# Low half of the fp16 hidden activations: two GpSimd operations replaced by one scalar-tensor-tensor on VectorE

### What is the reference?

```python
def ternary_linear(x, W, b, threshold=THRESHOLD):
    Wq = ternarize(W, threshold)
    return jnp.einsum('bsd,hd->bsh', x, Wq) + b
...
h = ternary_linear(x, W1, b1)
h = jax.nn.gelu(h, approximate=False)
y = ternary_linear(h, W2, b2)
return fp4_activation(y)
```

### Which lines change?

One VectorE operation in place of two GpSimd operations.

`hidden_low` leaves GpSimd's body and comes into VectorE's body in eight places. One scalar-tensor-tensor computes `h * hscale - hh`, and `h` is no longer scaled in place. The semaphore between the two old operations is gone. What waits for `hh_done` and `hl_done` is as before.

```diff
-            def hidden_low(b, q):
-
-                wait_apart(pool, pool_held, hh_done, b, q + 1)
-                o = slice(2 * (q % 2), 2 * (q % 2) + 2)
-                g.tensor_scalar(h[:, o], h[:, o], hscale, 0.0, ALU.mult, ALU.add).then_inc(hs2_done.sem, 1)
-                wait(pool, hs2_done, b, q + 1)
-                g.tensor_tensor(hl[:, o], h[:, o], hh[:, o], ALU.subtract).then_inc(hl_done.sem, 1)
...
+            def hidden_low(b, q):
+
+                wait(dve, hh_done, b, q + 1)
+                o = slice(2 * (q % 2), 2 * (q % 2) + 2)
+                t.scalar_tensor_tensor(hl[:, o], h[:, o], hscale, hh[:, o], ALU.mult, ALU.subtract).then_inc(hl_done.sem, 1)
...
                 at(dt_a, b + 1, 0)
                 at(dt_a, b + 1, 1)
+                at(hidden_low, b - 1, 0)
                 at(product_out, b + 1, C_OUT, 0)
                 at(inverse_prefix, b + 1, 0)
+                at(hidden_low, b - 1, 1)
                 at(inverse_prefix, b + 1, 1)
                 at(product_out, b + 1, C_OUT, 1)
+                at(hidden_low, b - 1, 2)
                 at(running_sum, b + 1, 0)
                 at(x_quantised, b + 2)
+                at(hidden_low, b - 1, 3)
                 at(running_sum, b + 1, 1)
                 at(projected, b + 2)
                 at(mixer_out, b)
+                at(hidden_low, b - 1, 4)
                 at(conv, b + 2, 0)
+                at(hidden_low, b - 1, 5)
                 at(conv, b + 2, 1)
+                at(hidden_low, b - 1, 6)
                 at(prefix, b + 1, 0)
+                at(hidden_low, b - 1, 7)
                 at(conv_scales, b + 2)
```

More of the change, by code:

```diff
@@ L252, in build @@
         NQ = KH // 2
-        hh_done, hs2_done, hl_done, h_used = sig("hh_done", NQ), sig("hs2_done", NQ), sig("hl_done", NQ), sig("h_used", NQ - 1)
+        hh_done, hl_done, h_used = sig("hh_done", NQ), sig("hl_done", NQ), sig("h_used", NQ - 1)
         y_done, y_out, ymx_done, ym_done = sig("y_done", 2), sig("y_out", 32), sig("ymx_done", 2), sig("ym_done")
@@ L575, in body @@
                 at(dt_b, b + 1, 0)
-                at(hidden_low, b - 1, 0)
                 at(dt_b, b + 1, 1)
                 at(residual, b)
-                at(hidden_low, b - 1, 1)
-                at(hidden_low, b - 1, 2)
-                at(hidden_low, b - 1, 3)
                 at(conv, b + 2, 0)
                 at(conv, b + 2, 1)
[L584 to L587, removed]
                 at(mixer_rsqrt, b)
```

### Where does the old version spend its time?

One profiled execution on the slowest core, in us unless ns is written; L12 is line 12 of the kernel. 1 busy time (PEld: TensorE's weight loads), 2 busy tenths in 40 slices (PEclk: granted clock), 3 DMA queues, 4 the chain that ended last, 5 costly groups with the idle time before them and its releaser, 6 DMA issues.

```text
span 1219.2 us, 11703 instructions
## 1 busy us (share of the span) xinstructions
PE 614.6 (50%) x3834; PEld 426.5 (35%) x3834; DVE 1003.0 (82%) x1381; ACT 520.4 (43%) x708; POOL 514.9 (42%) x399
## 2 busy tenths in 40 slices
PE   0310531213615873677467557765774586292900
PEld 0100421112404651454255336434542463261600
DVE  2869888969999989998999899899989997725054
ACT  6250523134126453555256345436543544352533
POOL 2544247143244465346435633553554336342411
PEclk9855775566857886798678868877887789596955
DMA  9403211001000200010020001000100010014026
GB/s 365 170 0 138 87 70 69 0 1 52 1 0 1 70 1 17 28 43 1 17 70 1 0 19 69 0 0 17 52 0 17 0 52 1 34 36 169 4 77 216
DMA packets 18397, 59.84 MB, mean 49 GB/s; under 512 B 1713, under 2 KB 1713, under 8 KB 15281
## 3 DMA queue, kind: packets, MB, share of 16 engines
q1 hardware_dynamic: 18352, 59.29, 13.2%
HBM read 46.70 MB, written 12.58 MB: 49 GB/s over the span
## 4 chain that ended last, share of the span: by engine, by line
DVE 55%; PE 18%; issue 15%; POOL 7%; ACT 3%; DMA 1%; DVEq 0%; SPq 0%; POOLq 0%; ACTq 0%
DVE work L983 5%; PE big L1364 5%; DVE work L1030 4%; PE pair L1478 4%; DVE work L1055 4%; PE hid L1468 3%; DVE work L1138 3%; DVE work L1036 3%; POOL work L453 2%; DVE work L1044 2%; DVE work L1014 2%; PE two L1427 2%; DVE work L1064 2%; DVE work L1082 2%; DVE work L897 2%
## 5 line engine op out<-in xcount | busy, mean ns | idle before, releaser
L1364 PE MATMUL big<-work,w_dt 128*128 128x256 bf16 x512 | 94.6, 371 | 128.7 <-DVE work L1014 93.4
L505 POOL TENSOR_SCALAR work<-work,sc 128x512 f32<-128x512 f32 x64 | 63.2, 988 | 205.0 <-ACT work L757 204.8
L1364 PE MATMUL big<-work,w_x 128*128 128x256 bf16 x1024 | 131.6, 293 | 14.0 <-issue 10.5
L1478 PE MATMUL pair<-w_late,work 128*128 128x512 f16 x512 | 125.2, 391 | 3.7 <-POOL work L507 3.7
L1468 PE MATMUL hid<-work,w_late 128*128 128x256 f16 x1024 | 123.3, 274 | 5.9 <-ACT work L749 2.8
L1364 PEld LDWEIGHTS big<-work,w_dt 128*128 128x128 fp8e4 x512 | 66.6, 132 | 158.6 <-issue 134.6
L1364 PEld LDWEIGHTS big<-work,w_x 128*128 128x128 fp8e4 x1024 | 107.3, 106 | 35.6 <-issue 16.5
L1468 PEld LDWEIGHTS hid<-work,w_late 128*128 128x128 f16 x1024 | 100.1, 98 | 28.9 <-ACT work L749 4.5
L749 ACT ACTIVATE work<-hid,pk,sc 128x256 f32<-128x256 f32 x128 | 70.3, 563 | 60.1 <-PE hid L1468 57.1
L983 DVE SCALAR_TENSOR_TENSOR work<-work,pk 128x256 f32<-128x256 f32 x128 | 81.0, 700 | 0.8 <-POOL work L483 0.8
L507 POOL TENSOR_TENSOR work<-work 128x512 f16<-128x512 f32 x64 | 79.2, 1237 | 5.3
(11 more groups left out here) (195 smaller groups left out, 1625.2 us busy)
## 6 DMA issues: line engine op xcount, KB each, us to landing
work<-x SPq DMA_DIRECT2D x16, 512.0 KB, 5.7
work<-w SPq DMA_DIRECT2D x8, 1024.0 KB, 4.8
work<-wx SPq DMA_DIRECT2D x7, 1024.0 KB, 23.7
w_late<-wdt SPq DMA_DIRECT2D x4, 1024.0 KB, 14.1
work<-ctxt SPq DMA_DIRECT2D x8, 512.0 KB, 4.0
x_dram<-work SPq DMA_DIRECT2D x8, 512.0 KB, 3.0
y_dram<-work SPq DMA_DIRECT2D x16, 256.0 KB, 2.0
work<-x_dram SPq DMA_DIRECT2D x8, 512.0 KB, 5.9
```

The costliest lines, as they stand in the source:

```text
L505: g.tensor_scalar(h[:, o], h[:, o], hscale, 0.0, ALU.mult, ALU.add).then_inc(hs2_done.sem, 1)
L1364: last = t.matmul(big[use % NB][:, j], w[:, k, n0 + j * P:n0 + (j + 1) * P], rhs[:, k], start=(k == 0), stop=(k == kn - 1))
L1478: last = t.matmul(pair[i][:], part_[:, o, i * P:(i + 1) * P], w2v[:, m], start=(m == 0 and n == 0), stop=(m == KH - 1 and n == 1))
```

### How fast was the old version?

| what | value |
|---|---|
| median of 3 runs | 1220.38 us (1219.65 to 1220.54) |
| span of the profiled execution | 1219.2 us |
| VectorE busy | 1003.0 us, 82% of the span, 1381 instructions |
| GpSimd busy | 514.9 us, 42%, 399 instructions |
| ScalarE busy | 520.4 us, 43% |
| TensorE matmul busy | 614.6 us, 50% |
| chain that ended last | VectorE 55%, TensorE 18%, issue 15%, GpSimd 7%, ScalarE 3% |
| scaling on GpSimd, L505, 64 times | 63.2 us, mean 988 ns |
| subtraction on GpSimd, L507, 64 times | 79.2 us, mean 1237 ns |

### Faster or slower?

The edit cost 1.1% of the run time.

The changed kernel takes 1232.51 us (median of 4 runs, 1232.07 to 1233.19) beside 1220.02 us for the kernel before on the same chip (1217.44 to 1220.54): a ratio of 1.0107, with a 95% interval of 1.0092 to 1.0121. It is slower by about 12.5 us. The profiled execution has a span of 1230.8 us; that of before has 1219.2 us.

A forecast was written before the change was run, and what follows sets the result against it. The prediction took VectorE to bound the kernel. It added +0.7 us a body, +5 us over seven full bodies, took off some 2 us in the last feed-forward, and expected 1222 us, range 1211 to 1234.

The forecast's parts named there:

- +0.7 us a body: Sum for one body: 3.9 us (six added operations) + 2.0 + 1.0 (new waits) - 6.2 (relief).
- The price of an added operation: Each of eight operations added to VectorE per body costs about 0.65 us after overlap, 5.2 us a body.
- The relief: VectorE's two-input operations shorten without `hidden_low` on GpSimd: 2.0 us prefix scans, 3.2 us taps, 1 us others back.
- the running sum: Its 1.3 us of relief is lost again, since TensorE's projection and `mixer_out` set the pace there.
- The new waits in a full body: VectorE waits for `hh`: 2.0 us lost at step 4, up to 1 us at step 1.
- over seven full bodies: The sum of +0.7 us a body, taken over seven full bodies, makes +5 us.
- GpSimd is waited for only by `output`: GpSimd idles often and only `output` waits for it, so what it gives up frees no time by itself.
- The gain at the end: The last feed-forward, where nothing else fills VectorE, gains some 2 us from a shorter chain.
- The way to the other side: Wider relief, GpSimd's operations moving to harmless places: 1 us less a body, about 1212 us; faster by over 0.2%: chance 0.34.

### Why the prediction named the right side and fell short in size

The forecast was 1222 us, slower, in a range of 1211 to 1234; measured were 1232.5 us. The main cause of the loss is that VectorE, which takes its instructions in program order, stood waiting for the high half that ScalarE writes, with ready work behind the wait. Body 6, the first body without a batch b + 2 to project and convolve, became 8.4 us longer (98.4 us against 90.0), and the bodies 1 to 5 together 6.8 us. With the prefix stage moved ahead of those waits in body 6 alone, same instructions on the same engine, the kernel took 1221.9 us and body 6 took 89.9 us. With the low halves of that one batch put back on GpSimd, it took 1222.4 us. With the low half of step 4 moved behind the first half of the convolution, which takes away the wait there, it took 1222.0 us in the median of five runs, two of which took 1226.2 us. With both, 1217.5 us, ratio 0.9978 (0.9965 to 0.9991).

That the side came out right is in part luck. The forecast of a slower kernel rested on +0.7 us a body, a small difference between terms of 1 to 6 us, with a chance of 0.42, and more than half of the measured loss came from a body that it had not looked at; the measured time lies 1.5 us inside the upper end of the range. Its sum is also loose: 1220.4 + 5 - 2 is 1223 us and not 1222.

**The price of an added operation was right.** About 0.65 us were taken for each. It lasts 0.749 us, and the next one starts 0.66 us behind its start (682.43 to 683.09 us).

**The relief was right, in kind and size.** The forecast was 6.2 us a body back, and 1.3 us of the running sum beside it that would be lost again, because two-input operations of VectorE run longer beside GpSimd's. All other work of VectorE became 46.5 us shorter over eight batches, against 47.9 us added. In the bodies 1 to 5 it became 41.0 us shorter, 8.2 us each, of which the running sum is 1.5 us; 6.7 us are left beside the forecast 6.2. About 0.8 us of the 2.0 us that the inverse prefix gained came another way than forecast: its first scan had run beside GpSimd's scaling of the residual, which moved ahead with `dt_b`. With GpSimd given two operations of the old shapes, whose result nothing reads, at the old places, the time went to 1272.6 us and VectorE's busy time from 1004.4 to 1047.4 us. The Trainium skill, on the page "SBUF — State Buffer" (section "Who interferes with whom"), states that a VectorE instruction with two SBUF inputs contends with a GpSimd instruction that reads SBUF. The trace agrees: four scans took 3.72 us beside GpSimd's scaling and subtraction and 2.44 us without.

**The running sum gave nothing, as said.** In the body between 626 and 746 us it is 1.3 us shorter, and VectorE then waits for TensorE in the projection: these four waits are 0.38, 1.01, 0.97 and 0.18 us, where three of 0.79, 0.18 and 0.27 us stood before. Over the bodies 1 to 5 the running sum is 7.7 us shorter; the fourth low half, which the forecast put into the same slack, takes 3.3 us of that (0.66 us each), and the waits in the projection rise from 5.1 to 8.3 us.

**The new waits in a full body were right.** 2.0 us were forecast at step 4 and 1.95 to 2.02 were measured in the bodies 1 to 5; up to 1 us was forecast at step 1, and 0.82 to 0.91 us were measured. The sum of a body was +0.7 us; measured was 6.8 / 5 = +1.4 us. VectorE's busy time fell by 2.2 us a body (542.6 to 531.5 us over five), as the forecast's terms have it (5.2 less 6.2 and 1.3). Its idle time rose by 3.6 us and not by 3.0: 2.9 us ahead of the low halves, 0.6 us in the projection.

**The step that failed is "over seven full bodies".** The forecast added the sum of one body seven times, and body 6 was counted as a full one. It has no batch b + 2, and so nothing of the projection and the convolution stands between the low halves. There the fourth to seventh waited 2.79, 3.00, 2.72 and 2.72 us, the last three at the pace of one feed-forward step, 3.47 us. The forecast read one middle body and multiplied it; the term for body 6 was +0.7 us and measured +8.4 us. VectorE is busy in body 6 as long as before (75.5 us against 75.3), so almost nothing but idle time was added. With the prefix stage moved ahead there, the first of these four waits stayed at 2.79 us, the other three fell to 0, 1.63 and 0 us, and body 6 took 89.9 us. The end of the timeline of before would have shown it: GpSimd's low halves of the fifth to eighth step (L505) start about 3.5 us apart there, while VectorE was busy with the prefix stage from 1015.24 us on.

```profile
1017.50 1.28 POOL L505 TENSOR_SCALAR work<-work,sc 128x512 f32<-128x512 f32 x1 [6.67 <-ACT work L757]
...
1020.98 1.01 POOL L505 TENSOR_SCALAR work<-work,sc 128x512 f32<-128x512 f32 x1
...
1024.45 1.14 POOL L505 TENSOR_SCALAR work<-work,sc 128x512 f32<-128x512 f32 x1 [0.98 <-ACT work L757]
...
1027.92 0.69 POOL L505 TENSOR_SCALAR work<-work,sc 128x512 f32<-128x512 f32 x1 [0.25 <-ACT work L757]
...
1030.23 0.69 POOL L534 TENSOR_TENSOR sm<-sm,cst 128x2 f32<-128x2 f32 x1
```

A smaller step failed in the same place: "GpSimd is waited for only by `output`". In body 6 of the kernel before, VectorE's norm stood idle for 4.29 us and started at 1030.95 us, just when GpSimd's reciprocal root (L534) ended, which stood behind the last low half; the code has the norm wait for it, though the profile names TensorE. The change took this wait away too, and body 6 still became longer, since the waits that it brought are longer.

**The gain at the end was there.** 2 us were forecast for the last feed-forward; from the end of body 6 to the end of the kernel the profiled executions differ by 2.2 us (157.3 to 155.1). No run isolates it, and executions with the same instructions in that stretch differ by nearly as much (155.1 and 153.4 us).

**The way to the other side** was said to be a relief wider by 1 us a body, with GpSimd's own operations moving to harmless places, to 1212 us (seven bodies of 1 us less than 1222 make 1215). In the bodies 1 to 5 the relief was wider by about 0.5 us each, and GpSimd's `dt_b` moved from the clamps of the products to other operations of VectorE, which gave 1.2 us in the whole kernel. What brings the time just below the kernel before, to 1217.5 us, is placing the same instructions so that they find their input ready.

### What carries over to other kernels?

Moving an operation to an engine that runs in program order cost its length here and also the waits for its input that stood ahead of ready work; place it behind work that lasts until the input is there. Check that placing in each shape that the loop body takes, the bodies at the end with stages missing above all: here one thinned-out body lost more than the five full ones together. And price the relief too: GpSimd's work had lengthened VectorE's other operations by about as much as the same result costs on VectorE itself.

### What did the runs show of the hardware?

A tensor-scalar of VectorE that started behind GpSimd's `dt_b` lasted until `dt_b` had ended. The rows are of VectorE before, and of VectorE and GpSimd after:

```profile
639.44 2.97 DVE L1044 TENSOR_SCALAR work<-work,sc 128x256 f32<-128x256 f32 x8
...
641.10 5.42 DVE L1028 TENSOR_SCALAR work<-work,sc 128x256 f32<-128x256 f32 x8
...
641.33 2.38 POOL L490 TENSOR_TENSOR work<-work 128x1024 f32<-128x1024 f32 x1 [10.45 <-DVE work L1020]
```

Of the eight after, the first had started before `dt_b` and took 0.41 us. The second started at 641.42 us, 0.09 us behind `dt_b`, and took 2.44 us, to 641.33 + 2.38 = 643.71 us and 0.15 us more. The third took 1.13 us beside the next GpSimd operation, and the others 0.40 to 0.41 us. Of the eight before, the last took 0.71 us, beside the start of GpSimd's work, and the others 0.41 us. The same page and section of the Trainium skill says, of VectorE's two-port modes, that whoever issues first gets the shared pair of ports for the whole instruction and the other blocks. The second of the eight agrees, with 2.44 us behind the start of a `dt_b` of 2.38 us; whether these tensor-scalars ran in such a mode no run shows.

That moving the low half off GpSimd would bring `dt_b` forward into these tensor-scalars was not in the forecast's sum. In the whole kernel they became 7.5 us longer (32.5 to 40.0), while the clamps of the products, which `dt_b` used to meet, became 8.7 us shorter (60.8 to 52.1).
